# Spreading the attention values over the heads' places by small transfers, with new instruction orders on all engines

**Profiler page.** How to read it: one execution, slowest core, us unless ns; L and a number is a source line. 1 busy time by engine, 2 the same in 40 slices (tenths; PEclk the granted TensorE clock), 3 DMA queues, 4 the chain that set the end, 5 groups by cost and what they waited for, 6 DMA issues and landing times.

```text
span 252.2 us, 5282 instructions
## 1 busy us (share of the span) xinstructions
PE 245.6 (97%) x2056; PEld 221.5 (88%) x2056; DVE 163.6 (65%) x386; ACT 150.0 (59%) x298; POOL 85.4 (34%) x92
## 2 busy tenths in 40 slices
PE   8979998999999999999999999999999999999995
PEld 7768886999999999888888999889998999899995
DVE  0559799998886558998738779959234422922521
ACT  2447986896688986678693555444547454745400
POOL 3288625774141507686402000005004990000000
DMA  7993722132000131261500000003200450000011
GB/s 243 378 321 132 270 62 69 44 127 86 0 3 3 47 82 44 85 206 40 166 7 0 4 0 1 3 0 96 73 0 26 144 166 0 3 0 0 3 43 42
DMA packets 13464, 19.02 MB, mean 75 GB/s; under 512 B 1136, under 2 KB 8960, under 8 KB 13440
## 3 DMA queue, kind: packets, MB, share of 16 engines
q1 hardware_dynamic: 13440, 18.69, 22.7%
HBM read 17.64 MB, written 1.05 MB: 74 GB/s over the span
## 4 chain that ended last, share of the span: by engine, by line
PE 88%; DVE 3%; DMA 2%; SPq 2%; POOL 2%; ACT 1%; issue 1%; POOLq 0%; DVEq 0%; ACTq 0%
PE psum L366 84%; DMA raw<-w 2%; POOL w1l L719 2%; ACT w1h L625 1%; PE psum L406 1%; PE psum L454 1%; PE psum L428 1%; PE psum L432 1%; PE psum L472 1%; SPq L314 1%; SPq L336 0%; DVE nk L787 0%; DVE w1l L898 0%; SPq L343 0%; DVE x2t_l L859 0%
## 5 line engine op out<-in xcount | busy, mean ns | idle before, releaser
L637 ACT ACTIVATE hid_h<-psum,keep_sb 128x512 fp32r<-128x512 f32 (+1 forms) x80 | 48.5, 606 | 64.2 <-PE psum L366 59.2
L903 DVE TENSOR_TENSOR hid_l<-hid,hid_h 128x512 fp32r<-128x512 f32 (+1 forms) x80 | 49.9, 636 | 51.1 <-ACT hid L638 50.9
L366 PE MATMUL psum<-w2h,hid_h 128*128 128x256 f32 x256 | 73.3, 286 | 0.0
L366 PE MATMUL psum<-w2h,hid_l 128*128 128x256 f32 x256 | 72.4, 283 | 0.0
L366 PE MATMUL psum<-w2l,hid_h 128*128 128x256 f32 x256 | 72.4, 283 | 0.0
L366 PE MATMUL psum<-x2t_h,w1h 128*128 128x512 f32 (+1 forms) x160 | 57.3, 358 | 1.2 <-DVE x2t_l L859 1.2
L366 PE MATMUL psum<-x2t_l,w1h 128*128 128x512 f32 (+1 forms) x160 | 56.0, 350 | 0.0
L366 PE MATMUL psum<-x2t_h,w1l 128*128 128x512 f32 (+1 forms) x160 | 55.5, 347 | 0.0
L366 PEld LDWEIGHTS psum<-w2h,hid_h 128*128 128x128 f32 x256 | 48.9, 191 | 2.4
L366 PEld LDWEIGHTS psum<-w2l,hid_h 128*128 128x128 f32 x256 | 48.9, 191 | 1.7
L366 PEld LDWEIGHTS psum<-w2h,hid_l 128*128 128x128 f32 x256 | 48.9, 191 | 0.0
(11 more groups left out here) (95 smaller groups left out, 306.3 us busy)
## 6 DMA issues: line engine op xcount, KB each, us to landing
raw<-w SPq DMA_DIRECT2D x48, 256.0 KB, 2.9
xt<-x_t SPq DMA_DIRECT2D x6, 384.0 KB, 4.4
head_sb<-head_t SPq DMA_DIRECT2D x3, 384.0 KB, 3.6
out<-acc SPq DMA_DIRECT2D x8, 128.0 KB, 2.1
b_sb<-b_rows SPq DMA_DIRECT2D x1, 512.0 KB, 4.6
head_sb<-x_t SPq DMA_DIRECT2D x1, 384.0 KB, 7.4
hid<-first SPq DMA_DIRECT2D x1, 256.0 KB, 4.7
keep_sb<-keep SPq DMA_DIRECT2D x1, 170.5 KB, 5.0
```

The lines of the kernel that those rows point to most:

```text
L366: return pe.matmul(o, a, b, start=first, stop=last, skip_group_check=not group)
L637: act.activation(hid_h[:, fc, 0:width], ps, ACT.Relu, bias=b1)
L903: dve.tensor_tensor(hid_l[:, fc, 0:width], hid[:, k % HR, 0:width], hid_h[:, fc, 0:width].bitcast(F32), ALU.subtract).then_inc(hidl_ready, 1)
```

**Old kernel.**

| | before |
|---|---|
| median of 3 executions | 254.66 us (254.45 to 254.77) |
| profiled execution, its own time | 254.25 us |
| its span | 252.2 us |
| TensorE matmul busy | 245.6 us (97%) |
| VectorE busy | 163.6 us (65%) |
| ScalarE busy | 150.0 us (59%) |
| POOL busy | 85.4 us (34%) |
| share of the chain of waits on TensorE | 88% |
| DMA packets, bytes | 13464, 19.02 MB |

**Task.**

```python
# patch embedding: (64, 3, 64, 64) -> (64, 16, 256)
out = einsum('bnf,of->bno', patches(x), W) + b + pos_emb
# attention on layernorm(h), per head (HD = 16)
q_c = einsum('bhtl,dl->bhtd', einsum('bhtd,ld->bhtl', xh, W_DQ), W_UQ)
q_c_norm = rms_norm(q_c, q_norm_w);  q = concat([q_c_norm, einsum('bhtd,rd->bhtr', q_c_norm, W_QR)])
kv = einsum('bhtl,dl->bhtd', einsum('bhtd,ld->bhtl', xh, W_DKV), W_UKV)
k_c, v_c = kv[..., :HD], kv[..., HD:]
k = concat([rms_norm(k_c, k_norm_w), einsum('bhtd,rd->bhtr', xh, W_KR)])
attn = softmax(einsum('bhqd,bhkd->bhqk', q, k) * scale + causal)
out = einsum('bhtd,od->bhto', einsum('bhqk,bhkd->bhqd', attn, v_c), W_O)
# experts on layernorm(h): F = 1024, E = 4
u = sigmoid(einsum('bsd,do->bso', x, Wu) + bu)[..., 0];  k = clip(ceil(u * 4), 1, 4)
y = einsum('bsef,efd->bsed', relu(einsum('bsd,edf->bsef', x, W1) + b1), W2) + b2
# token s at step i uses expert (s + i - 1) % 4, weighted u / i where k >= i
```

**Change tried.** The value spread becomes four transfers per group, issued by SyncE, each from 32 partitions of `vt` to the same 32 partitions of `vs`, in runs of 16 float32 (64 bytes): 512 runs in each transfer, 2048 per group, 16384 in all. The other places keep the zeros written once at the start. `context` waits for the four landings. The steps `values` of POOL and ScalarE are gone. All five orders are new: among other things POOL takes the splits `lo.2` that VectorE had, VectorE takes the key spreads 1, 4, 6 and 7 that ScalarE had, `lo.9` and `lo.10` go to VectorE and all of `hi.8` but one, `hi.10` and all but one of `hi.5` to `hi.7` to ScalarE, `power.1` stands ahead of `lo.0.2` on POOL, and on TensorE more patch products stand between `hnt` and `proj` steps of the first groups. SyncE sends `v.0` after `w.7` and `v.1` after `w.10`, with `x.6`, `x.7` and further weights behind them.

```diff
 SP_ORDER = """
-w.0-5 x.4 w.6-7 x.5 w.8 x.6 w.9 x.7 w.10-11 b2 w.12-47
+w.0-3 x.4 w.4-5 x.5 w.6-7 v.0 x.6 w.8-10 v.1 x.7 w.11 b2 w.12-21 v.2-5 w.22-32 v.6-7 w.33-47
 """
 PE_ORDER = """
-patch.0.0-5 setup patch.1.0-1 setupv patch.1.2-5 hnt.0 patch.2.0-1 proj.0 patch.2.2 hnt.1 patch.2.3-4 proj.1
-patch.2.5 patch.3.0 keys.0 patch.3.1-5 scores.0 patch.4.0 keys.1 patch.4.1-5 probs.0 patch.5.0 hnt.2 patch.5.1-3
-hnt.3 scores.1 context.0 patch.5.4-5 probs.1 patch.6.0-3 context.1 x2t.0 patch.6.4-5 patch.7.0-4 proj.2 x2t.1
-patch.7.5 up.0.0 proj.3 up.0.1-2 keys.2 up.0.3-4 hnt.4 scores.2 up.0.5-6 keys.3 up.0.7 down.0.0 up.1.0 down.0.1
+patch.0.0-5 setup patch.1.0-1 setupv patch.1.2-5 hnt.0 patch.2.0-2 proj.0 patch.2.3-5 patch.3.0 hnt.1 patch.3.1-3
+proj.1 patch.3.4-5 keys.0 hnt.2 patch.4.0-3 scores.0 patch.4.4-5 keys.1 patch.5.0-3 probs.0 patch.5.4 scores.1
+patch.5.5 patch.6.0 context.0 hnt.3 patch.6.1-3 probs.1 patch.6.4-5 patch.7.0-1 context.1 proj.2 x2t.0 patch.7.2-5
+x2t.1 proj.3 up.0.0-1 keys.2 up.0.2-3 scores.2 up.0.4-5 keys.3 up.0.6-7 down.0.0 scores.3 up.1.0 down.0.1 up.1.1
...
 ACT_ORDER = """
-hi.0.0-2 hnt.0 squares.0 hnt.1 root.0 squares.1 hi.0.3 hi.1.0 root.1 queries.0 values.1 hi.1.1-2 exp.0 queries.1
-keys.1 hnt.2 probs.0 hi.1.3 hi.2.0 exp.1 hi.2.1-2 probs.1 hi.2.3 hi.3.0 hnt.3 hi.3.1 x2t.0 hi.3.2 sigmoid.0
+hi.0.0-1 hnt.0 hi.0.2-3 squares.0 hi.1.0-1 hnt.1 root.0 hi.1.2-3 squares.1 queries.0 root.1 hnt.2 hi.2.0-2 exp.0
+queries.1 hi.2.3 probs.0 hi.3.0-2 exp.1 hnt.3 hi.3.3 probs.1 squares.2 x2t.0 root.2 x2t.1 squares.3 hidden.0.0-1
...
 DVE_ORDER = """
-position resid.0 stats.0 norm.0 setupv setupw resid.1 stats.1 norm.1 values.0 sums.0 normqk.0 values.1 sums.1
-resid.2 keys.0 normqk.1 resid.3 softmax.0 stats.2-3 norm.2 resid.4 stats.4 norm.3 softmax.1 context.0 resid.5
-logits.0 x2.0 lo.2.0 context.1 logits.1 resid.6 x2t.0 x2.1 norm.4 route.0 conditions.0 lo.2.1 values.2 sums.2 x2t.1
+position resid.0 stats.0 setupv norm.0 setupw resid.1 stats.1 values.0 norm.1 sums.0 resid.2 stats.2 normqk.0
+values.1 norm.2 sums.1 keys.0 normqk.1 softmax.0 resid.3-4 keys.1 stats.3-4 norm.3 softmax.1 context.0 resid.5
+logits.0 resid.6 x2.0 context.1 sums.2 x2t.0 x2.1 resid.7 values.2 logits.1 x2t.1 normqk.2 sums.3 values.3 low.0.0
...
 POOL_ORDER = """
-power.0 lo.0.0-2 power.1 values.0 lo.0.3 lo.1.0-1 power.2 lo.1.2 power.3-4 lo.1.3 power2.0-1 values.2-3 lo.3.0-3
-power.5-7 power2.2-3 values.5 lo.4.0-2 power2.4 lo.4.3 power2.5 hi.5.0-3 hi.6.0-2 values.6-7 hi.6.3 hi.7.0-3
-power2.6-7 hi.8.0-3 lo.9.0-3 hi.10.0 lo.10.0 hi.10.1 lo.10.1 hi.10.2 lo.10.2 hi.10.3 lo.10.3
+power.0 lo.0.0-1 power.1 lo.0.2-3 lo.1.0 power.2 lo.1.1-3 lo.2.0-2 power.3 lo.2.3 power.4 lo.3.0-1 power2.0 lo.3.2-3
+power2.1 power.5-7 power2.2-3 lo.4.0-3 lo.5.0-2 power2.4 lo.5.3 lo.6.0 power2.5 hi.6.1 lo.6.2-3 lo.7.0-3 power2.6-7
+hi.8.3
 """
...
+            def spread_values(g):
+                sp.wait_ge(vt_ready, g + 1)
+                if g < 2:
+                    sp.wait_ge(zero_done, 1)
+                else:
+                    sp.wait_ge(ctx_done, g - 1)
+
+                for n in range(4):
+                    rows = slice(32 * n, 32 * (n + 1))
+                    sp.dma_start(vs[rows, g % 2, :, :, :, n, 0:HD].rearrange("p c j h d -> p (c j h) d"),
+                                 vt[rows, g % 2, :, :].rearrange("p c (x d) -> p (c x) d", d=HD)).then_inc(v_spread[g % 2], 16)
...
             def context(g):
                 pe.wait_ge(pt_ready, g + 1)
-                pe.wait_ge(v_ready, g + 1)
+                pe.wait_ge(v_spread[g % 2], 64 * (g // 2 + 1))
...
-            def values(g):
-                pool.wait_ge(vt_ready, g + 1)
-                if g >= 2:
-                    pool.wait_ge(ctx_done, g - 1)
-                if g:
-                    pool.wait_ge(v_ready, g)
-                for n in range(4):
-                    r = pool.tensor_scalar(vs[:, g % 2, :, :, :, n, 0:HD].rearrange("p c j h d -> p (c j h) d"),
-                                           vt[:, g % 2, :, :].rearrange("p c (x d) -> p (c x) d", d=HD),
-                                           kp("quad")[:, n:n + 1], None, ALU.mult)
-                r.then_inc(v_ready, 1)
...
             def values(g):
                 dve.wait_ge(proj_done, g + 1)
                 if g >= 2:
-                    dve.wait_ge(v_ready, g - 1)
+                    dve.wait_ge(v_spread[g % 2], 64 * (g // 2))
```

More of the change, by code:

```diff
@@ new lines @@
+patch.5.5 patch.6.0 context.0 hnt.3 patch.6.1-3 probs.1 patch.6.4-5 patch.7.0-1 context.1 proj.2 x2t.0 patch.7.2-5
+x2t.1 proj.3 up.0.0-1 keys.2 up.0.2-3 scores.2 up.0.4-5 keys.3 up.0.6-7 down.0.0 scores.3 up.1.0 down.0.1 up.1.1
+down.0.2 up.1.2 down.0.3 up.1.3 down.0.4 probs.2 up.1.4 down.0.5 probs.3 up.1.5 context.2 down.0.6 context.3 up.1.6
+down.0.7 up.1.7 down.1.0 hnt.4-5 x2t.2-3 proj.4 up.2.0 down.1.1 up.2.1 down.1.2 up.2.2 down.1.3 proj.5 up.2.3
+down.1.4 up.2.4 down.1.5 up.2.5 down.1.6 up.2.6 down.1.7 keys.4 up.2.7 down.2.0 up.3.0 down.2.1 up.3.1 down.2.2
@@ new lines @@
+keys.5 scores.4 hnt.6 up.3.2 scores.5 down.2.3 up.3.3 hnt.7 down.2.4 up.3.4 down.2.5 up.3.5 down.2.6 up.3.6 down.2.7
+probs.4 up.3.7 down.3.0 up.4.0 down.3.1 context.4 probs.5 up.4.1 down.3.2 context.5 up.4.2 down.3.3 up.4.3 x2t.4
+down.3.4 x2t.5 up.4.4 down.3.5 proj.6-7 up.4.5 down.3.6 up.4.6 down.3.7 up.4.7 keys.6-7 down.4.0 scores.6 up.5.0
+scores.7 down.4.1 up.5.1 probs.6-7 down.4.2 up.5.2 context.6-7 down.4.3 up.5.3 down.4.4 up.5.4 down.4.5 x2t.6-7
+up.5.5 down.4.6 up.5.6 down.4.7 up.5.7 down.5.0 up.6.0 down.5.1 up.6.1 down.5.2 up.6.2 down.5.3 up.6.3 down.5.4
@@ L75 @@
+up.6.4 down.5.5 up.6.5 down.5.6 up.6.6 down.5.7 up.6.7 down.6.0 up.7.0 down.6.1 up.7.1 down.6.2 up.7.2 down.6.3
+up.7.3 down.6.4 up.7.4 down.6.5 up.7.5 down.6.6 up.7.6 down.6.7 up.7.7 down.7.0 up.8.0 down.7.1 up.8.1 down.7.2
+up.8.2 down.7.3 up.8.3 down.7.4 up.8.4 down.7.5 up.8.5 down.7.6 up.8.6 down.7.7 up.8.7 down.8.0 up.9.0 down.8.1
+up.9.1 down.8.2 up.9.2 down.8.3 up.9.3 down.8.4 up.9.4 down.8.5 up.9.5 down.8.6 up.9.6 down.8.7 up.9.7 down.9.0-7
 """
 ACT_ORDER = """
-hi.0.0-2 hnt.0 squares.0 hnt.1 root.0 squares.1 hi.0.3 hi.1.0 root.1 queries.0 values.1 hi.1.1-2 exp.0 queries.1
@@ new lines @@
+queries.1 hi.2.3 probs.0 hi.3.0-2 exp.1 hnt.3 hi.3.3 probs.1 squares.2 x2t.0 root.2 x2t.1 squares.3 hidden.0.0-1
+root.3 queries.2 hidden.0.2-5 queries.3 hidden.0.6-7 sigmoid.0 hidden.1.0-2 exp.2 hidden.1.3 exp.3 probs.2
+hidden.1.4 probs.3 hidden.1.5-7 hnt.4-5 x2t.2-3 squares.4 hidden.2.0 root.4 hidden.2.1-2 sigmoid.1 hidden.2.3
+squares.5 hidden.2.4 root.5 hidden.2.5-6 queries.4 hidden.2.7 hi.4.0 hidden.3.0 hi.4.1 hidden.3.1 hi.4.2 queries.5
+hi.4.3 hnt.6 hidden.3.2 exp.4 hidden.3.3 exp.5 hnt.7 hidden.3.4-6 hi.5.0 probs.4 hidden.3.7 hi.5.1 hidden.4.0 hi.5.2
@@ L87 @@
+probs.5 hi.5.3 hidden.4.1 hi.6.0 hidden.4.2-3 x2t.4-5 hi.6.2 hidden.4.4 hi.6.3 squares.6-7 root.6-7 hidden.4.5-6
+hi.7.0 hidden.4.7 queries.6-7 hi.7.1-3 hidden.5.0 exp.6-7 hidden.5.1 probs.6-7 hidden.5.2-4 sigmoid.2 x2t.6-7
+hidden.5.5-7 hidden.6.0-7 hi.8.0-2 hidden.7.0-6 hi.9.0-2 hidden.7.7 hi.9.3 hi.10.0 hidden.8.0 hi.10.1-3 hidden.8.1-6
+hi.11.0-2 hidden.8.7 hi.11.3 hidden.9.0-7
 """
 DVE_ORDER = """
-position resid.0 stats.0 norm.0 setupv setupw resid.1 stats.1 norm.1 values.0 sums.0 normqk.0 values.1 sums.1
@@ L90 @@
-resid.2 keys.0 normqk.1 resid.3 softmax.0 stats.2-3 norm.2 resid.4 stats.4 norm.3 softmax.1 context.0 resid.5
-logits.0 x2.0 lo.2.0 context.1 logits.1 resid.6 x2t.0 x2.1 norm.4 route.0 conditions.0 lo.2.1 values.2 sums.2 x2t.1
-resid.7 lo.2.2 normqk.2 values.3 low.0.0 sums.3 low.0.1 keys.2 low.0.2 normqk.3 low.0.3-4 lo.2.3 low.0.5 softmax.2
-low.0.6 keys.3 stats.5-6 low.0.7 softmax.3 stats.7 norm.5 context.2 logits.2 low.1.0 x2.2 low.1.1 context.3 logits.3
-norm.6 x2t.2 x2.3 low.1.2-3 route.1 conditions.1 values.4 norm.7 low.1.4-5 x2t.3 low.1.6 weights.0-1 sums.4 values.5
@@ L95 @@
[L95 to L99, removed]
@@ L100 @@
-low.6.2 bias.1.1 low.6.3 bias.1.2 low.6.4 bias.1.3 low.6.5-6 mix.5 lo.8.0 low.6.7 lo.8.1-3 low.7.0-6 mix.6 low.7.7
-low.8.0-6 mix.7 lo.11.0-1 low.8.7 lo.11.2-3 low.9.0-6 mix.8 low.9.7 mix.9
+position resid.0 stats.0 setupv norm.0 setupw resid.1 stats.1 values.0 norm.1 sums.0 resid.2 stats.2 normqk.0
+values.1 norm.2 sums.1 keys.0 normqk.1 softmax.0 resid.3-4 keys.1 stats.3-4 norm.3 softmax.1 context.0 resid.5
+logits.0 resid.6 x2.0 context.1 sums.2 x2t.0 x2.1 resid.7 values.2 logits.1 x2t.1 normqk.2 sums.3 values.3 low.0.0
@@ new lines @@
+keys.2 normqk.3 low.0.1-3 route.0 conditions.0 low.0.4 keys.3 low.0.5 norm.4 low.0.6 stats.5 low.0.7 stats.6
+weights.0 low.1.0-1 norm.5 softmax.2 low.1.2 softmax.3 stats.7 low.1.3-4 context.2-3 x2.2 low.1.5 x2.3 low.1.6-7
+x2t.2-3 mix.0 logits.2 norm.6 values.4 sums.4 low.2.0 logits.3 norm.7 route.1 conditions.1 normqk.4 low.2.1-2
+values.5 weights.1 low.2.3 sums.5 low.2.4 normqk.5 low.2.5-6 keys.4 mix.1 low.2.7 low.3.0-1 keys.5 softmax.4-5
```

(21 more changed lines are left out.)

**Forecast.** The prediction took TensorE to bound the kernel, with only the first 142 us able to give time. It summed 254.66 us - 1.7 (gaps regained) + 0.2 (transfers) to about 253.1 us, range 250.8 to 256.5 us.

**After the run.** New time over old: 1.0072, so slower.

The changed kernel takes 256.38 us (median of 7; 255.44 to 256.69) where the kernel before takes 254.56 us (median of 7 in the same comparison). The ratio is 1.0072, 95% interval 1.0054 to 1.0089: slower by 1.8 us. The forecast was 253.1 us: the time lies inside its range of 250.8 to 256.5 us, but on the other side of the kernel before. The profiled execution took 256.38 us, with a span of 254.6 us.

What follows compares the result with a forecast made beforehand.

Steps and rivals of the forecast that it cites:

- its last run: TensorE's last 107.41 us, one unbroken run of expert products after the last attention step, which the change leaves as it is.
- 1.7 us come back of the 2.65 us in which TensorE stood: Gaps of TensorE from 16 and 40 us, together 2.65 us; some two thirds expected back, 1.7 us.
- freed time on POOL and ScalarE counts only through the order: 23.6 us of POOL's value passes and eight shorter ScalarE ones go; not on the path setting the end.
- The price of the transfers: Cost of 16384 packets of 64 bytes on the DMA engines, set against the gain as 0.2 us.
- The bound was 68 ns a packet: Price of earlier packets, as upper estimate: one group's 2048 packets hold all 16 DMA engines for 8.7 us.
- nearly filled: From 20 to 30 us, DMA share 0.58: spreads of groups 0 and 1 nearly fill what is free.
- took off 0.2 us: Allowance against the gain for the transfers, 0.2 us; later groups were held to have slack behind expert products.
- The way to a longer time that I named: Group 1's spread or x.7 lands 4 us late, TensorE stands at context.1 or patch.7: 257 us; slower in all 0.26.

**Why the prediction was wrong.**

**What decided.** The kernel became slower by 1.8 us (256.38 against 254.56 us, ratio 1.0072) by two things together, its new instruction lists and the 64-byte transfers of the first two groups. The lists put steps of the attention behind splits of expert weights, on ScalarE and POOL, and the transfers hold those weights back. Both halves are needed for the whole loss. With the old lists of the four computing engines and the new transfers the kernel took 254.30 us (0.9989) with the transfers in gaps of SyncE's list, and 254.51 us (1.0005) with them at the change's own places. With the new lists and the transfers of the first two groups cut to one run of 64 bytes per partition it took 255.25 us (1.0026, 1.0009 to 1.0043). With both it is 1.0072. Of the 0.72%, then, about 0.26 belong to the new lists with the early packets nearly gone, and the other 0.46, or 1.2 us, to the early packets under these lists. The part that the trace shows is TensorE's wait for ScalarE's exponentials of groups 0 and 1, 1.29 and 1.01 us, at 30 and 36 us; it fell to 0.2 us in all with every transfer cut. The exponentials' inputs were ready at 25.99 and 32.54 us, and ScalarE, busy with splits or waiting for their weights, began them at 29.53 and 35.50 us.

**That TensorE bounds the kernel and its last run stays as it is: right.** It was 107.41 us for 708 products and is 108.79 us for 714, about 152 ns each in both.

**That 1.7 us come back of the 2.65 us in which TensorE stood, at 16 us and at 40 to 44 us: right as to those places.** TensorE is busy all of the 2 us from 16, where it was busy 0.53 us, and it misses 0.68 us of the 4 us from 40, where it missed 1.18 us: 2.0 us came back there. By TensorE's work done the changed kernel is 2.0 us ahead of the kernel before at 28 us of time. The gain was real and was lost by 37 us, at places where TensorE had not stood before.

**That freed time on POOL and ScalarE counts only through the order: right, and not followed up.** I took the moved steps as gains and did not ask what the new lists put ahead of the attention. They show it without a trace: ScalarE has three splits of newly loaded weights right ahead of each of the first two exponentials (`hi.2.0-2 exp.0`, `hi.3.0-2 exp.1`), where the old list had them later, and POOL has two right ahead of a root (`lo.3.0-1 power2.0`). I counted the move of four splits from VectorE to POOL as relief for VectorE; each takes about 1.3 us on POOL against 0.69 us on VectorE, and a root behind them let the norm that needs it begin at 37.78 us and not at 35.26 us. The norm itself then took 1.36 us and not 0.41 us, as VectorE's norm steps did not end before a POOL split that was under way when they began. This is the step that failed: the reordering was counted as 1.7 us of gain alone, and a term for new waits of TensorE was missing from the sum. Those on the two exponentials, 1.29 and 1.01 us, alone undid the gain, and 0.9 us of listed waits came later, at 69 us.

**The price of the transfers: wrong twice, and not worked out.** The bound was 68 ns a packet, by which two groups hold all 16 DMA engines for 17.4 us. Between 20 and 30 us, 42% of the engines' time was free, or 4.2 us; the prediction called that nearly filled, where its own price overfills it four times, and then took off 0.2 us, which follows from neither. 10.9 ns were measured, so a group's 2048 packets hold the 16 DMA engines for 1.4 us and not for 8.7. The Trainium skill, "DMA: Bandwidth & Descriptors", section "Why small descriptors are slow (HBM only)", says that transfers from SBUF to SBUF do not suffer the penalty of small descriptors. This case's trace agrees only in part: a packet took a sixth of the time of a larger one, but 64 bytes in 10.9 ns are 5.9 bytes per ns, against 20 for the kernel's larger packets (18.69 MB in 13440 packets of 68 ns), so each byte took over three times as long. And 0.2 us was the cost in the sum, where 1.2 us were measured under the new lists and none under the old. What a transfer costs depends here on what the engine that wants the data behind it has next in its list.

**The way to a longer time that I named: wrong in place, and near in size by chance.** I had TensorE standing 4 us at the context of group 1 or at the last patch group, for a spread or a patch input that lands late, and 257 us from it. Neither wait occurs; a spread lands a median 2.1 us after its issue, and the context of group 0 comes at 32.6 us. What was held back were the weights in the same queue, w.8 to w.10, wanted by ScalarE, whose list I had not looked at. That the time of 256.38 us came near 257 us is luck.

**What is left open.** Repairing single places did not give the time back: with the exponentials set ahead it took 258.23 us (a new wait of 2.8 us for norm 3), with POOL's roots set ahead too 256.97 us, or 255.83 and 256.73 us in the two executions at a granted clock of 1.000 (a new wait of 2.2 us at the transpose of group 1, 1.7 us of it from norms that ran beside POOL's splits), with the two spreads later on SyncE 258.43 us, or 255.81 and 257.20 us in the two executions whose mean granted clock was not below 0.99. That the new lists are needed rests on the runs with the old lists on all four computing engines; that it is ScalarE's and POOL's lists, and not TensorE's or VectorE's, is argued from the waits in the trace, and which single entry costs how much is not shown. Nor did a run move the four splits back to VectorE, which would price the norms' delay. A later stall, at 69 us, with 0.9 us of listed waits, where the new TensorE list comes to the transposes of groups 2 and 3 and the projection behind them before VectorE is ready, is in every run with the new lists and in none with the old ones. With two expert steps set ahead of it the kernel took 259.84 us and the wait only moved, so its worth in the total is argued and not shown. Why the packets of two groups, 2.8 us of the 16 engines together, hold the weights back so far, while SyncE took 3.30 us to issue the first group's spread with the packets cut and 3.96 us with them, isn't settled between the queue and the engines.

**What to carry to other kernels.**

When a change frees an engine and rewrites its list, read the list for what now stands ahead of each step on the critical path, and price that wait at the landing time of its data, not at the engine's busy time: an engine that follows its list in order turns a late transfer of something else into a stall. Put a step that others wait for (a root, an exponential) ahead of work on prefetched data, or give that work to an engine with no such step. Before moving work to POOL, look at what VectorE does beside it: here norm steps of 0.41 us became 1.36 us beside a split. Test transfers and orders apart; here the transfers with the old orders cost nothing net, and the new orders with the transfers cut gained 2 us early and gave it all back.

**What the hardware showed that I had not expected.**

- A VectorE norm step (0.37 to 0.42 us alone) that began while POOL ran a weight split did not end before it: in 44 of 45 cases in ten traces it ended 0.15 us after the split, after up to 1.36 us.
- A 64-byte packet from SBUF to SBUF cost 10.9 ns of one DMA engine, a sixth of the 68 ns mean of the kernel's larger packets, and a transfer of 512 of them landed 2.1 us after its issue (median of 32).
- The issue of one such transfer held SyncE about as long with 512 runs (0.63 us at the median) as with one run in each of 32 partitions (0.59 us). Four of them held it for 2.4 us at least. The issue of a weight transfer of 256 KB took 0.34 us at the median (L326).
- Two programs with the same instructions up to 45 us had 2.3 and 4.0 us of the same wait. The changed kernel spread over 255.44 to 256.69 us and the one with all transfers cut over 253.87 to 257.03 us (the last at a clock of 0.993), while the one with the old lists and all transfers stayed in 253.55 to 254.74 us. That a list which waits for data at its landing time passes on its jitter fits this, but is not shown.
- In 12 of the 36 executions of the other kernels with the new lists the mean granted TensorE clock was 0.986 to 0.993; in none of the 20 with the old lists and the transfers was it below 0.998. One of 45 executions of the kernel before took 345.22 us at a clock of 0.659. No profiled execution is among these, so what TensorE did before the clock fell is not on record.
